# State space layers: spreading x instead of u, and dt in two halves

**Trace summary.** How to read it: one execution, slowest core, us unless ns; L and a number is a source line. 1 busy time by engine, 2 the same in 40 slices (tenths; PEclk the granted TensorE clock), 3 DMA queues, 4 the chain that set the end, 5 groups by cost and what they waited for, 6 DMA issues and landing times. The chain is left out here.

```text
span 2374.1 us, 27083 instructions
## 1 busy us (share of the span) xinstructions
PE 1866.9 (79%) x8349; PEld 667.2 (28%) x8349; DVE 1915.4 (81%) x3076; ACT 1222.9 (52%) x1742; POOL 1130.4 (48%) x1089
## 2 busy tenths in 40 slices
PE   4683787788788877888886458558998999999996
PEld 4571222222222222222221247412222222222222
DVE  6433799999999899999989763459899899899991
ACT  0223555556555555556554002105777677677774
POOL 2671767667676666786858227521301501320101
PEclk9896777777878787777786559758999999899998
DMA  6112332333322322333221211220020020020000
GB/s 160 36 51 69 77 66 46 67 71 72 72 54 54 71 46 62 72 72 72 58 50 36 86 34 52 69 73 21 21 78 18 23 81 25 17 86 25 19 20 13
DMA packets 116687, 130.40 MB, mean 55 GB/s; under 512 B 29966, under 2 KB 65602, under 8 KB 116546
## 3 DMA queue, kind: packets, MB, share of 16 engines
q1 hardware_dynamic: 93030, 115.15, 20.5%
q0 software_dynamic: 5120, 10.50, 1.6%
q10 hardware_dynamic: 18396, 3.03, 0.7%
HBM read 67.68 MB, written 24.64 MB: 39 GB/s over the span
## 5 line engine op out<-in xcount | busy, mean ns | idle before, releaser
L819 POOL TENSOR_TENSOR mamba_dBu<-mamba_u_rep,mamba_Bs 128x1024 f32<-128x1024 f32 x256 | 599.3, 2354 | 253.8 <-DVE mamba_hs L1174 177.5
L1854 DVE TENSOR_REDUCE tail_top<-tail_ps_m 128x1 f32<-128x512 f32 x1024 | 637.9, 683 | 57.6 <-PE tail_ps_m L1738 51.0
L1615 ACT ACTIVATE tail_pT<-tail_ps_s 128x1024 f32<-128x1024 f32 x512 | 505.4, 1023 | 236.5 <-PE tail_ps_s L1749 236.5
L940 ACT ACTIVATE mamba_psA<-mamba_dt_rep,weights_aneg 128x512 f32<-128x512 f32 x512 | 350.2, 689 | 463.7 <-DVE mamba_hs L1174 461.8
L1055 PE MATMUL mamba_psY<-mamba_hC,weights_sel_y 128*64 128x512 f32 x1024 | 363.0, 799 | 66.9 <-DVE mamba_hC L1183 66.9
L1738 PE MATMUL tail_ps_m<-tail_ks,tail_qs 48*128 48x512 bf16 x1024 | 349.7, 405 | 72.8 <-DVE tail_top L1854 35.2
L1174 DVE TENSOR_TENSOR_SCAN mamba_hs<-mamba_psA,mamba_dBu 128x512 f32<-128x512 f32 x256 | 298.5, 1207 | 51.8 <-POOL mamba_dBu L819 33.1
L1174 DVE TENSOR_TENSOR_SCAN mamba_hs<-mamba_psA,mamba_state,mamba_dBu 128x512 f32<-128x512 f32 x256 | 314.2, 1268 | 25.0 <-POOL mamba_dBu L819 14.3
L1183 DVE TENSOR_TENSOR mamba_hC<-mamba_hs,mamba_psC 128x1024 f32<-128x1024 f32 x256 | 306.0, 1196 | 4.3 <-issue 2.5
L1749 PE MATMUL tail_ps_s<-tail_qs,tail_ks 51*128 51x512 bf16 x1024 | 295.9, 389 | 1.2 <-ACT tail_pT L1615 1.1
L1049 PE MATMUL mamba_psC<-mamba_dblS,weights_sel_c 16*128 16x512 f32 x256 | 191.0, 834 | 128.5 <-DVE mamba_hC L1183 128.5
(11 more groups left out here) (269 smaller groups left out, 2111.3 us busy)
## 6 DMA issues: line engine op xcount, KB each, us to landing
mamba_Bs<-b_rows SPq DMA_DIRECT2D x32, 1024.0 KB, 10.0
mamba_dt_rep<-mamba_part SPq DMA_DIRECT2D x64, 256.0 KB
mamba_u_rep<-mamba_part SPq DMA_DIRECT2D x64, 256.0 KB, 4.9
moe_w<-in_L_ffn_W_dram SPq DMA_DIRECT2D x16, 512.0 KB, 9.3
q_rows<-tail_part SPq DMA_DIRECT2D x24, 256.0 KB, 3.4
tail_qs<-q_rows SPq DMA_DIRECT2D x64, 96.0 KB, 2.5
tail_ks<-k_rows SPq DMA_DIRECT2D x64, 96.0 KB, 2.5
k_rows<-tail_part SPq DMA_DIRECT2D x18, 256.0 KB, 3.9
```

Of the source, the lines that this page charges most:

```text
L819: pool.tensor_tensor(dBu[:, g % B_RING], u_rep[:, k, 2 * h:2 * h + 2, :], Bs[:, k, p:p + 1, :].broadcast_to([P, 2, W]), ALU.mult).then_inc ...
L940: act.activation(psA[:, n % A_RING], dt_rep[:, u % 2, q], ACT.Exp, scale=aneg[:, layer(u), p, q:q + 1]).then_inc(s["dA"], 1)
L1615: act.activation(pT[:, t % 2, j, :], ps_s[:, j, :], ACT.Exp, scale=SCALE).then_inc(s["prob"], 1)
L1854: v.tensor_reduce(top[:, g % 2, j, q, c:c + 1], bank(("max", k, m)), AX.X, ALU.max).then_inc(s["read_v"], 1)
```

**Timings so far.**

- time, median of 3 runs: 2371.65 us (2369.42 to 2375.25)
- profiled execution, its own time: 2375.97 us
- its span in the profile: 2374.1 us
- busy of the span: VectorE, TensorE, ScalarE, GpSimd: 81%, 79%, 52%, 48%
- 235 to 1250 us (state space stage): VectorE busy: 923.92 of 1015 us
- the same stretch: TensorE, GpSimd, ScalarE busy: 823.04, 707.66, 567.56 us
- the same stretch: granted TensorE clock: 0.77 of full speed
- dBu product on GpSimd, 128x1024 f32: 256 of them, 2354 ns each
- scan on VectorE, 128x512 f32: 512 of them, 1207 and 1268 ns
- product with C on VectorE, 128x1024 f32: 256 of them, 1196 ns

**Computes.**

```python
dt = softplus(einsum('blr,er->ble', dt, dtp_w) + dtp_b)
A = -exp(A_log)
dA = exp(dt[..., None] * A)
dBu = (dt * xc)[..., None] * Bm[:, :, None, :]
# over the tokens t:
h = dA_t * h + dBu_t
y = einsum('bn,ben->be', C_t, h)
```

**Modification.** x (called xc) is spread to all partitions by DMA, into the buffer that held u, as soon as it is there. dt is added up in two halves of the channels, each with a semaphore, four transfers and a landing count of its own. GpSimd multiplies the spread x by the spread dt, half by half, in place, ahead of groups 0 and 1 of the unit; the product of dt and x on the unspread rows is gone. Waits on u's landing elsewhere become waits on x's or dt's.

```diff
@@ sync
             for u in range(UNITS):
                 k, n = u % 2, u // 2 + 1
+                sp.wait_ge(s["xc"], HALVES * (u + 1))
+                if u >= 2:
+                    sp.wait_ge(s["dBu"], GROUPS * (u - 1))
+                for q in range(2):
+                    for r in range(2):
+                        sp.dma_start(u_rep[64 * r:64 * r + 64, k, q::2, :],
+                                     xc[64 * q:64 * q + 64]).then_inc(x_landed[k], 16)
                 sp.wait_ge(s["dbl"], u + 1)
...
-                sp.wait_ge(s["dt"], u + 1)
                 if u >= 2:
                     sp.wait_ge(s["dA"], 2 * GROUPS * (u - 1))
-                for q in range(2):
-                    for r in range(2):
-                        sp.dma_start(dt_rep[64 * r:64 * r + 64, k, q::2, :],
-                                     dt[64 * q:64 * q + 64]).then_inc(dt_landed[k], 16)
-                sp.wait_ge(s["u"], u + 1)
-                for q in range(2):
-                    for r in range(2):
-                        sp.dma_start(u_rep[64 * r:64 * r + 64, k, q::2, :],
-                                     u_in[64 * q:64 * q + 64]).then_inc(u_landed[k], 16)
+                for h in range(HALVES):
+                    sp.wait_ge(s["dt"], HALVES * u + h + 1)
+                    for q in range(2):
+                        for r in range(2):
+                            sp.dma_start(dt_rep[64 * r:64 * r + 64, k, 2 * h + q, :],
+                                         dt[64 * q:64 * q + 64, h]).then_inc(dt_landed[k][h], 16)
@@ gpsimd
             def steps(u):
                 pool.wait_ge(s["base"], 2 * u + 2)
-                pool.tensor_tensor(dt, over, m_sp, ALU.add).then_inc(s["dt"], 1)
-                pool.wait_ge(s["dt"], u + 1)
-                pool.wait_ge(s["xc"], HALVES * (u + 1))
-                pool.tensor_tensor(u_in, dt, xc[:], ALU.mult).then_inc(s["u"], 1)
+                for h in range(HALVES):
+                    pool.tensor_tensor(dt[:, h], over[:, h], m_sp[:, h], ALU.add).then_inc(s["dt"], 1)
+
+            def weigh(u, h):
+                k, n = u % 2, u // 2 + 1
+                pool.wait_ge(x_landed[k], 64 * n)
+                pool.wait_ge(dt_landed[k][h], 64 * n)
+                x = u_rep[:, k, 2 * h:2 * h + 2, :]
+                pool.tensor_tensor(x, x, dt_rep[:, k, 2 * h:2 * h + 2, :], ALU.mult).then_inc(s["u"], 1)
+                pool.wait_ge(s["u"], HALVES * u + h + 1)

             def inject(g):
...
+                if i < HALVES:
+                    weigh(u, i)
                 if i == 0:
-                    pool.wait_ge(u_landed[k], 64 * n)
                     pool.wait_ge(b_landed[k], 32 * n)
@@ scalar, decay(g)
-                if i == 0:
-                    act.wait_ge(dt_landed[u % 2], 64 * (u // 2 + 1))
+                if i < HALVES:
+                    act.wait_ge(dt_landed[u % 2][i], 64 * (u // 2 + 1))
```

More of the change, by code:

```diff
@@ L703, in mamba_stage @@
         over, e_sp, ln_sp, m_sp = (part[:, k] for k in range(4))
-        dt, u_in = e_sp, ln_sp
+        dt = e_sp
         dt_rep = mem.sb("dt_rep", [P, 2, 2 * HALVES, W])
@@ L720, in mamba_stage @@
         s = {n: mem.sem(n) for n in names}
-        b_landed, dt_landed, u_landed = ([mem.sem(f"{n}{k}_landed") for k in range(2)] for n in ("b", "dt", "u"))
+        b_landed, x_landed = ([mem.sem(f"{n}{k}_landed") for k in range(2)] for n in ("b", "x"))
+        dt_landed = [[mem.sem(f"dt{k}{h}_landed") for h in range(HALVES)] for k in range(2)]
         def sequence(e):
@@ L734, in _ @@
                 sp.wait_ge(s["b_stored"], 16 * (u + 1))
-                if u >= 2:
-                    sp.wait_ge(s["dBu"], GROUPS * (u - 1))
                 for r in range(2):
@@ L884, in silus @@
                     act.wait_ge(s["diag"], u)
-                    act.wait_ge(s["u"], u)
+                    if u:
+                        act.wait_ge(x_landed[(u - 1) % 2], 64 * ((u - 1) // 2 + 1))
                     for h in range(HALVES):
@@ L902, in softplus_parts @@
                 l = layer(u)
-                if u:
-                    act.wait_ge(dt_landed[(u - 1) % 2], 64 * ((u - 1) // 2 + 1))
-                    act.wait_ge(u_landed[(u - 1) % 2], 64 * ((u - 1) // 2 + 1))
+                for h in range(HALVES if u else 0):
+                    act.wait_ge(dt_landed[(u - 1) % 2][h], 64 * ((u - 1) // 2 + 1))
                 for h in range(HALVES):
@@ L1137, in log_small @@
                 if u:
-                    v.wait_ge(s["dt"], u)
+                    v.wait_ge(s["dt"], HALVES * u)
                 v.tensor_scalar(m_sp, e_sp, EDGE, None, ALU.min).then_inc(s["m"], 1)
```

**Predicted.** VectorE was taken to set the state space stage's pace, except at unit starts. 2371.65 us less 26.5 (26 at unit starts, 0.5 at the stage's start) gave 2345 us, range 2335 to 2360 us.

**Outcome.** The kernel now needs 1.2% less time.

The changed kernel took 2341.36 us, the median of 4 runs (2337.35 to 2342.89), against 2371.18 us before, also 4 runs: a ratio of 0.9883, with a 95% interval of 0.9863 to 0.9903. It is faster by 29.8 us. The profiled execution took 2340.6 us.

A forecast was written before the change was run, and what follows sets the result against it.

The forecast's parts named there:

- What bounds the stage: State space stage: VectorE sets the pace at 3.7 us a group, GpSimd's dBu (2.35 us) keeping ahead except at unit starts.
- The size at unit starts: Unit starts behind the first: about 1.9 of 2.4 us come back at each, fourteen times, 26 us.
- The landing of dt's first half: Unit start: ready about 704.9, issues end about 708.4, landing 4.1 us later, about 712.5; first dBu at 717.2.
- The extra GpSimd product: GpSimd in each unit: the added product of 2.35 us is hidden in its idle time.
- The start of the stage: First unit: second group still waits for two weighings and two dBu in a row; 0.5 us saved.
- The way to the other side: Unit starts: eight smaller transfers land no sooner than 717.8, 2.35 us more lost 15 times, about 2407 us; slower: 0.04.

**Why the prediction came out right, and where it was off.**

**The cause.** The kernel became 29.8 us faster (2371.18 to 2341.36 us, ratio 0.9883) because the chain from dt to GpSimd's first product dBu of a unit (the sum, the spreading by DMA, the product; a unit is 512 tokens of one layer and sequence) no longer ends behind VectorE's last work of the unit before. Before, VectorE waited for GpSimd's dBu at all 15 unit starts behind the first, 30.6 us in all; after, at two of them, 3.0 us. At the unit start near 700 us GpSimd's first dBu stood 16.5 us after the sum of dt began, and stands now after 11.9 us, while VectorE is free after about 14 us in both. With only the transfers of x moved back behind those of dt, the kernel took 2413.56 us, slower than before. With dt left whole it took 2356.35 us, and with dt and u halved but x not spread 2353.47 us, so that each of the two parts alone gives about half of the gain.

**What bounds the stage.** I said VectorE, except at unit starts. So it is: its busy time did not change, and the stretch from first scan to last shrank by 30.7 us, as much as the kernel.

**The size at unit starts: 26 us forecast, 27.6 us found.** I took 14 times 1.9 us (26.6 us, put down as 26) of the 2.4 us that one start lost. In the trace twelve starts lost 2.1 to 2.9 us each and three only 0.6 us, so my count was too high and my share too low, and the two nearly cancelled: that is luck. I expected 0.5 us to be left at each start, at the second dBu; it is nought at 13 of them, and 1.3 us at the other two.

**The landing of dt's first half was mis-sized.** I priced four half-size issues at the 3.46 us of the full ones and the landing at 4.1 us behind the last, which puts it 8.8 us after the sum began. The eight small issues took 5.00 us together, 0.63 us each, with a median of 2.3 us to landing, and GpSimd never waited for them behind the first unit: it began to weigh (to multiply the spread x by the spread dt) 7.1 us after the sum began, straight from its other work. With dt left whole, the rows landed 9.6 us after the sum began, GpSimd waited for them, and the kernel took 15.0 us more than the changed one: half of the gain is the halving.

The Trainium skill, DMA: Bandwidth & Descriptors, in the section on one DMA's anatomy, fits the time of one transfer issued by GpSimd as about 2.0 us plus its bytes over 436 GB/s. For the sync engine's transfers here that would be, as an estimate, 2.3 us for 128 KB and 2.6 us for 256 KB. For the small transfers the trace agrees (2.3 us); four of 256 KB in a row took a median of 4.4 us with dt left whole, and those of u in the kernel before took 4.9 us, so the measurement decides against it there. A single size-dependent term of 0.3 us would not make the difference that the halving made.

**The extra GpSimd product is hidden.** I said that its 2.35 us a unit lie in GpSimd's idle time. So they do, but for the first unit. Without the two weighings a unit the kernel took 2336.95 us, 4.4 us less, with the first scan 3.3 us earlier and the rest of the stage 0.9 us shorter.

**The start of the stage was taken with the wrong sign.** I counted 0.5 us saved at the stage's first unit. From the start of the sum to the second group's scan it is 18.7 us before and 20.0 us after: 1.3 us lost. dt's first half landed only 10.5 us after the sum began, and GpSimd waited 6.0 us for it. In this one unit x's four transfers stand ahead of the spreading of B (1 MB each, 10.0 us to landing), which goes out at 231.8 instead of 227.6 us (1.1 us of that is a later x), and dt's transfers follow it at 238.0 us. When dt and u were halved with x not spread at all, B went out at 228.0 us, and the first rows of u had landed 3.1 us after the end of their last issue, against about 6.7 us for dt's first half here. With x's transfers moved behind dt's, B went out at 226.5 us, and the longest of dt's transfers took 3.9 us to land, against 7.0 us in the changed kernel. That B's transfers stand in the way is an inference from these times; no run moved B alone.

**A gain that I did not count.** Ahead of VectorE's products with C stood 4.2 us of idle time before, in seven places, and 0.4 us after, in one. They are waits for TensorE. One of them in the kernel before, with TensorE's rows ahead of it:

```profile
1154.49 2.05 PE L1065 MATMUL mamba_pro<-weights_owT,mamba_yz 128*128 128x128 f32 x16
1156.47 1.12 PE L1049 MATMUL mamba_psC<-mamba_dblS,weights_sel_c 16*128 16x512 f32 x2
...
1157.69 1.22 DVE L1183 TENSOR_TENSOR mamba_hC<-mamba_hs,mamba_psC 128x1024 f32<-128x1024 f32 x1 [1.26 <-issue]
```

TensorE's product that spreads C ends at 1157.59 us, and VectorE's product begins 0.1 us later, though the profile names no releaser. All seven, and the one after, begin 0.1 us behind the end of such a product. What made TensorE late seven times before and once after isn't shown; its granted clock from the first scan to the last was 0.76 of full speed before and 0.78 after.

**How the parts add up.** From the first scan to the last, 27.6 us came back at unit starts, 1.5 us at the five short waits ahead of them and 3.8 us at the products with C, and the second group of the first unit lost 2.4 us: 30.5 of the 30.7 us. The forecast of 26.5 us held only the first of these, and at the stage's start a gain of 0.5 us in place of the loss, so part of its closeness to 29.8 us is luck.

**The way to the other side.** As the strongest way to a loss I named that eight small transfers land as late as u's four had, with 2407 us. The mechanism is real, as the run with x's transfers last shows (2413.56 us), but it isn't what this order does: eight half-size transfers land sooner than four full ones behind four others.

**What to carry to other kernels.**

Where a short chain ends with GpSimd or a DMA and the engine that sets the pace waits a little at each boundary, write down for one boundary when the last input lands and when the waiting engine is free, and multiply by the count of boundaries; that arithmetic gave the changed kernel and the one with x's transfers last to within 4 us. With dt left whole it gave up to 25 us over the changed kernel, and 15.0 were measured, since part of the wait at the start only replaced one for TensorE behind it. With halves alone it was 10 us too low: it left out a step ahead of the chain and more waits for TensorE. Move first what is known early (x), then halve what is left, and form the product of both on the side where the engine has idle time, even if it is twice the work. And look at what stands behind the chain's work on the same engine: GpSimd's sums and products of the new unit also delay the last dBu of the old one.

**What the runs showed of the hardware.**

VectorE's `tensor_scalar` on 128x1024 f32 took 0.68 to 0.70 us in 88 of its 96 executions in the state space stages of all six kernels. The other eight began while GpSimd was in a 128x1024 product, and took 1.95 to 2.63 us; none of the 88 did. Two places of the kernel after (timelines, the second with GpSimd's row ahead of it):

```profile
689.25 0.69 DVE L1149 TENSOR_SCALAR mamba_part<-mamba_part 128x1024 f32<-128x1024 f32 x1
...
1209.51 2.36 POOL L829 TENSOR_TENSOR mamba_dBu<-mamba_u_rep,mamba_Bs 128x1024 f32<-128x1024 f32 x1 [1.18 <-DVE mamba_hs L1184]
1210.46 1.96 DVE L1149 TENSOR_SCALAR mamba_part<-mamba_part 128x1024 f32<-128x1024 f32 x1
```

The slow one begins inside a dBu product that ends at 1211.87 us, and ends 0.55 us after it: it looks as if it waited for the product to end and then did its work. The Trainium skill, SBUF — State Buffer, in the section on who interferes with whom, says that a VectorE instruction in a two-port mode and GpSimd take a port pair in turn, each for a whole instruction; the rows agree. The scans, by contrast, kept 1208 and 1269 ns (1207 and 1268 before) although GpSimd was busy 39.8 us more. Moving GpSimd's work about can thus lengthen VectorE's `tensor_scalar`: the kernel with dt and u halved and x not spread has a second slow one, of 2.57 us, so that its mean from the first scan on is 897 ns, against 771 ns in the changed kernel, 2 us in all.
